# Linear attention layer: value tiles evicted by ScalarE, feature maps made by ScalarE and GpSimd

### What does this kernel compute?

```python
q = jnp.einsum('bld,ed->ble', x, Wq) + bq
k = jnp.einsum('bld,ed->ble', x, Wk) + bk
v = jnp.einsum('bld,ed->ble', x, Wv) + bv
phi_q = jax.nn.elu(q) + 1.0
phi_k = jax.nn.elu(k) + 1.0
...
kv_sum = jnp.cumsum(phi_k * v, axis=1)
context = (phi_q * kv_sum).reshape(B, L, D) * SCALE
return jnp.einsum('bld,ed->ble', context, Wo) + bo
```

### What was edited?

ScalarE now makes relu(-x) and relu(x) from the q and k tiles, then exp(-relu(-x)) in SBUF, which is min(exp(x), 1). It also copies the v tiles of the first three groups, with their bias, from PSUM to a new buffer `l_v`. GpSimd adds the two parts of the feature map. VectorE's product reads `l_v`; the last group's value tile is still read from PSUM by VectorE. GpSimd's bias additions and state additions are put in another order, with the first feature maps between them, and GpSimd negates the bias near the start of the kernel.

```diff
@@ -1691,12 +1691,14 @@
     k.l_xl = k.buffer("l_xl", 191.5 * KB, [P, NE, S], F32R)
     k.l_ctx = k.buffer("l_ctx", 86 * KB, [P, NE, S], F32)
     k.l_kv = k.buffer("l_kv", 102 * KB, [P, 2, S], F32)
+    k.l_v = k.buffer("l_v", 126 * KB, [P, NE - 1, S], F32)
     k.l_kv_sum = k.buffer("l_kv_sum", 106 * KB, [P, 2, S], F32)
     k.l_exp = k.buffer("l_exp", 44 * KB, [P, 2, 2, S], F32)
     k.l_relu = k.buffer("l_relu", 52 * KB, [P, 2, 2, S], F32)
     k.l_phi = k.buffer("l_phi", 177 * KB, [P, 2, 2, S], F32)
     k.l_out_bias = k.buffer("l_out_bias", 185 * KB, [P, E], F32)
     k.l_ones = k.buffer("l_ones", 42 * KB, [P, S], F32)
+    k.l_below_ok, k.l_exp_ok, k.l_product_ok = k.sems("l_below_ok", "l_exp_ok", "l_product_ok")
     (k.l_kv_ok, k.l_bias_in, k.l_out_bias_in, k.l_wo_in, k.l_w_hi_ok, k.l_w_lo_ok, k.l_ones_ok,
      k.l_xh_ok, k.l_x_bias_ok, k.l_phi_ok, k.l_sum_ok, k.l_ctx_ok) = k.sems(
         "l_kv_ok", "l_bias_in", "l_out_bias_in", "l_wo_in", "l_w_hi_ok", "l_w_lo_ok", "l_ones_ok", "l_xh_ok", "l_x_bias_ok", "l_phi_ok", "l_sum_ok", "l_ctx_ok")
@@ -1807,16 +1809,26 @@
         plan.wait_full(act, tag)
         if e >= 2:
             act.wait_ge(k.l_phi_ok, 2 * e - 3 + part)
-        bias = k.l_bias[:, part, e:e + 1]
-        nc.scalar.activation(k.l_exp[:, part, e % 2, :], plan.psum(tag), ACT.Exp, bias=bias)
-        plan.released(nc.scalar.activation(k.l_relu[:, part, e % 2, :], plan.psum(tag), ACT.Relu, bias=bias), tag)
+        below = k.l_exp[:, part, e % 2, :]
+        nc.scalar.activation(below, plan.psum(tag), ACT.Relu, scale=-1.0,
+                             bias=k.l_neg_bias[:, part, e:e + 1]).then_inc(k.l_below_ok, 1)
+        plan.released(nc.scalar.activation(k.l_relu[:, part, e % 2, :], plan.psum(tag), ACT.Relu,
+                                           bias=k.l_bias[:, part, e:e + 1]), tag)
+        act.wait_ge(k.l_below_ok, 2 * e + part + 1)
+        nc.scalar.activation(below, below, ACT.Exp, scale=-1.0).then_inc(k.l_exp_ok, 1)
 
     linear_input_high(k, act, NT - 1)
     act.wait_ge(k.l_w_lo_ok, NE)
     act.wait_ge(k.l_bias_in, 16)
+    act.wait_ge(k.l_neg_bias_ok, 1)
     for e in range(NE):
         for part in range(2):
             features(e, part)
+        if e < NE - 1:
+            tag = ("qkv", e, 2)
+            plan.wait_full(act, tag)
+            plan.released(nc.scalar.activation(k.l_v[:, e, :], plan.psum(tag), ACT.Identity,
+                                               bias=k.l_bias[:, 2, e:e + 1]), tag)
 
 
 
@@ -1838,21 +1850,12 @@
 def linear_vector(k, dve):
     nc, plan = k.nc, k.l_plan
 
-    def feature_maps(e):
-        for part in range(2):
-            tag = ("qkv", e, part)
-            plan.wait_released(dve, tag)
-            nc.vector.scalar_tensor_tensor(k.l_phi[:, part, e % 2, :], k.l_exp[:, part, e % 2, :], 1.0,
-                                           k.l_relu[:, part, e % 2, :], ALU.min, ALU.add).then_inc(k.l_phi_ok, 1)
-
     def context(e):
-        feature_maps(e)
-        tag = ("qkv", e, 2)
-        plan.wait_full(dve, tag)
+        plan.wait_released(dve, ("qkv", e, 2))
         dve.wait_ge(k.l_phi_ok, e * 2 + 2)
-        plan.released(nc.vector.scalar_tensor_tensor(k.l_kv[:, e % 2, :], plan.psum(tag), k.l_bias[:, 2, e:e + 1],
-                                                     k.l_phi[:, 1, e % 2, :], ALU.add, ALU.mult), tag)
-        plan.wait_released(dve, tag)
+        nc.vector.tensor_tensor(k.l_kv[:, e % 2, :], k.l_v[:, e, :], k.l_phi[:, 1, e % 2, :],
+                                ALU.mult).then_inc(k.l_product_ok, 1)
+        dve.wait_ge(k.l_product_ok, e + 1)
         nc.vector.tensor_tensor_scan(k.l_kv_sum[:, e % 2, :], k.l_ones[:], k.l_kv[:, e % 2, :], 0.0, ALU.mult,
                                      ALU.add).then_inc(k.l_sum_ok, 1)
         dve.wait_ge(k.l_sum_ok, e + 1)
@@ -1896,7 +1899,6 @@
     dve.wait_ge(k.l_bias_in, 16)
     for e in range(last):
         context(e)
-    feature_maps(last)
     plan.wait_full(dve, tag)
     dve.wait_ge(k.l_phi_ok, 2 * NE)
     last_product(0)
@@ -1925,6 +1927,15 @@
 def linear_gpsimd(k, pool):
     nc, plan = k.nc, k.l_plan
 
+    def feature_maps(e):
+        if e >= 2:
+            pool.wait_ge(k.l_ctx_ok, e - 1)
+        for part in range(2):
+            plan.wait_released(pool, ("qkv", e, part))
+            pool.wait_ge(k.l_exp_ok, 2 * e + part + 1)
+            nc.gpsimd.tensor_tensor(k.l_phi[:, part, e % 2, :], k.l_exp[:, part, e % 2, :],
+                                    k.l_relu[:, part, e % 2, :], ALU.add).then_inc(k.l_phi_ok, 1)
+
     def add_bias(tt):
         nc.gpsimd.tensor_tensor(k.x[:, tt, :], k.x[:, tt, :], k.l_out_bias[:], ALU.add).then_inc(k.l_x_bias_ok, 1)
 
@@ -1933,10 +1944,16 @@
     nc.gpsimd.memset(k.l_ones[:], 1.0).then_inc(k.l_ones_ok, 1)
     plan.wait_full(pool, ("xT3", NT - 1))
     pool.wait_ge(k.l_out_bias_in, 16)
-    for tt in range(NT):
-        add_bias(tt)
-    for n in range(DS - LATE, DS):
-        state_add(k, pool, n)
+    add_bias(0)
+    add_bias(1)
+    state_add(k, pool, DS - 3)
+    feature_maps(0)
+    state_add(k, pool, DS - 2)
+    add_bias(2)
+    add_bias(3)
+    state_add(k, pool, DS - 1)
+    for e in range(1, NE):
+        feature_maps(e)
     for tt in range(NT):
         norm_rstd(k, pool, 3, tt)
 
@@ -2252,6 +2269,8 @@
         k.f_sq_eps = keep("f_sq_eps", [P, NT], F32)
         k.f_inv_rms = keep("f_inv_rms", [P, NT], F32)
         k.l_bias = keep("l_bias", [P, 3, NE], F32)
+        k.l_neg_bias = keep("l_neg_bias", [P, 2, NE], F32)
+        k.l_neg_bias_ok, = k.sems("l_neg_bias_ok")
         k.psum = ctx.enter_context(nc.psum_tensor("psum", [P, 8, 512], F32))
         k.arena_size = (nc.sbuf_bytes_remaining - 64) // 64 * 64
         k.arena = (nc.sbuf_base + 63) // 64 * 64
@@ -2334,6 +2353,8 @@
             nc.gpsimd.memset(k.s_cut[:, 3:4], 1.0 + LN1P_CUT).then_inc(k.s_cut_ok, 1)
             nc.gpsimd.memset(k.s_cut[:, 4:5], ROOT / 4).then_inc(k.s_cut_ok, 1)
             nc.gpsimd.memset(k.s_cut[:, 5:6], HALF_SUM).then_inc(k.s_cut_ok, 1)
+            pool.wait_ge(k.l_bias_in, 16)
+            nc.gpsimd.tensor_scalar(k.l_neg_bias[:], k.l_bias[:, 0:2, :], -1.0, None, ALU.mult).then_inc(k.l_neg_bias_ok, 1)
             pool.wait_ge(k.mask_in, 16)
             nc.gpsimd.tensor_copy(k.mask_r[:], k.summed[:, 0, 0:P]).then_inc(k.consts_made, 1)
             pool.wait_ge(k.consts_made, CONSTS)
```

### What did one profiled run look like?

The page is one execution under the profiler, slowest core; times in us unless marked ns, Lnnn a source line. Parts: engine busy times, 40 slices in busy tenths (PEclk is TensorE's granted clock), DMA queues, the critical chain, the costliest instruction groups (busy, mean ns, idle before and its releaser), DMA issues.

```text
span 470.8 us, 6951 instructions; the slowest of 8 cores (465.4 to 470.8 us)
## 1 busy us (share of the span) xinstructions
PE 433.3 (92%) x2146; PEld 284.1 (60%) x2146; DVE 345.3 (73%) x483; ACT 235.8 (50%) x345; POOL 157.4 (33%) x150
## 2 busy tenths in 40 slices
PE   3899999999999999999999999998949957999995
PEld 2667798665654444743444444448738436999994
DVE  1835749898893886899999999986994685446443
ACT  3544454663473456779788885511403441353420
POOL 2042331433550123024565565676820143000001
PEclk9899999999999997999999999998979997999999
DMA  7800008431150010000035000000252004544301
GB/s 198 260 1 1 1 2 204 136 92 46 52 160 21 1 45 22 1 0 1 1 91 201 1 0 0 1 1 0 61 191 106 0 3 146 213 152 160 135 1 45
DMA packets 9940, 32.44 MB, mean 69 GB/s; under 512 B 1824, under 2 KB 2336, under 8 KB 8624
## 3 DMA queue, kind: packets, MB, share of 16 engines
q1 hardware_dynamic: 9904, 31.99, 21.6%
HBM read 31.46 MB, written 0.52 MB: 68 GB/s over the span
## 4 chain that ended last, share of the span: by engine, by line
PE 77%; DVE 10%; issue 4%; DMA 3%; ACT 2%; POOL 2%; SPq 1%; DVEq 0%; POOLq 0%; ACTq 0%
PE psum L1252 12%; PE psum L110 8%; PE psum L111 8%; PE psum L112 8%; PE psum L1268 8%; PE psum L591 4%; PE psum L1285 3%; DMA r_raw<-in_wqkv 3%; PE psum L478 3%; PE psum L1781 3%; PE psum L534 3%; PE psum L625 3%; PE psum L546 2%; DVE s_state L1476 2%; PE psum L630 2%
## 5 line engine op out<-in xcount | busy, mean ns | idle before, releaser
L1252 PE MATMUL psum<-f_xT,f_w 128*128 128x512 f32 (+2 forms) x208 | 79.0, 533 | 0.3 <-ACT f_xT L1343 0.3
L139 POOL TENSOR_TENSOR var_eps<-mean_var,ln_eps 128x1 f32<-128x1 f32 x20 | 9.0, 448 | 159.3 <-DVE mean_var L132 159.3
L1252 PEld LDWEIGHTS psum<-f_xT,f_w 128*128 128x128 f32 x208 | 36.1, 190 | 37.6 <-issue 37.1
L1616 POOL TENSOR_TENSOR s_decay<-s_decay,s_u 128x1024 f32<-128x1024 f32 x16 | 34.9, 2179 | 46.2 <-DVE s_state L1476 26.2
L1412 ACT ACTIVATE s_decay<-s_dt,s_a 128x512 f32<-128x512 f32 x60 | 38.4, 714 | 9.6 <-DVE s_state L1476 9.5
L1476 DVE TENSOR_TENSOR_SCAN s_state<-s_decay,s_state 128x1028 f32<-128x1028 f32 x16 | 40.2, 2514 | 1.0
L1268 PE MATMUL psum<-f_down,f_hT 128*128 128x512 f32 x88 | 39.6, 598 | 0.0
L110 PE MATMUL psum<-w_xl,w_hi 128*128 128x256 f32 x128 | 37.7, 294 | 0.9 <-DVE w_xl L2187 0.9
L111 PE MATMUL psum<-w_xh,w_lo 128*128 128x256 f32 x128 | 37.1, 290 | 0.0
L112 PE MATMUL psum<-w_xh,w_hi 128*128 128x256 f32 x128 | 37.1, 290 | 0.0
L1624 POOL TENSOR_TENSOR s_y<-s_y,s_state 128x1024 f32<-128x1024 f32 x16 | 35.2, 2197 | 4.8 <-DVE s_state L1486 3.8
(11 more groups left out here) (216 smaller groups left out, 1027.7 us busy)
## 6 DMA issues: line engine op xcount, KB each, us to landing
w_raw<-in_w_chunks SPq DMA_DIRECT2D x8, 1536.0 KB, 6.5
f_scales<-in_f_scales SPq DMA_DIRECT2D x17, 256.0 KB, 3.4
r_raw<-in_wqkv SPq DMA_DIRECT2D x3, 1024.0 KB, 11.1
l_raw<-in_l_w SPq DMA_DIRECT2D x4, 768.0 KB, 9.7
f_words<-in_f_words SPq DMA_DIRECT2D x4, 512.0 KB, 8.8
x<-in_x SPq DMA_DIRECT2D x4, 256.0 KB, 5.1
r_wo<-in_wout SPq DMA_DIRECT2D x1, 1024.0 KB, 11.0
l_wo<-in_l_wo SPq DMA_DIRECT2D x1, 1024.0 KB, 5.0
```

The source lines that it names most:

```text
L1252: done = nc.tensor.matmul(plan.psum((what, t))[:, tokens], k.f_w[:, col:col + P], k.f_xT[:, c, tokens], start=c == 0, stop=c == NE - 1)
L1616: k.nc.gpsimd.tensor_tensor(before, before, k.s_u[:, :, 0:BEFORE], ALU.mult).then_inc(k.s_weighed_ok, 1)
```

### How long did it take before?

| what | value |
|---|---|
| time of the two runs | 473.76 and 537.54 us (median 505.65) |
| time of the profiled execution | 472.42 us |
| its span, slowest core (all cores) | 470.8 us (465.4 to 470.8) |
| TensorE matmul busy | 433.3 us (92%) |
| VectorE busy | 345.3 us (73%) |
| ScalarE busy | 235.8 us (50%) |
| GpSimd busy | 157.4 us (33%) |
| chain that ended last | TensorE 77%, VectorE 10% |
| granted TensorE clock by core | 0.971 to 0.979 |

### What happened to the run time?

The kernel now needs 1.5% less time.

The kernel after the change takes 465.65 us (median of 9 runs, lowest 465.08), the kernel before 473.16 us (median of 8 runs, lowest 472.06). The ratio is 0.9845, with a 95% interval of 0.9831 to 0.9858: 7.3 us, or 1.5%, less. One run of each fell in a disturbed state of the chip (489.53 and 537.54 us) and is left out of the ratio.

The account below looks back on a forecast made before the run. TensorE was taken to bound the linear layer and the rest of the kernel. Removing the stall (6.5 us) and most of the slow restart (1.7 us), 8.2 us together, was to take 473 us to 465 us, range 461 to 472.

Parts of the forecast that it names:

- The stall and the slow restart: Linear layer: TensorE's 6.5 us idle for VectorE's first value product and 1.7 us of the half-clock restart go, 8.2 together.
- 4.5 us of work in 8.2 us of matmuls: Linear layer: ScalarE's work per group of matmuls, with added passes of about 0.7 us each, so it keeps up.
- some 3 us: Linear layer: ScalarE empties the value bank some 3 us after it is full.
- the early negation of the bias: GpSimd: costs under 0.5 us, since the bias lands about when the mask does.
- The output matmuls of the first three groups cover the last contexts, as TensorE covers them now: End of the linear layer: output matmuls of the first three groups keep TensorE busy while the last contexts are made.
- the last map: Linear layer: GpSimd's last feature map ends at about 358 us, where the value tile is full at 357.4.
- the last product: Linear layer: VectorE's last product starts near 358 us in place of 365.9.
- All behind the stage: After the linear layer: all that follows VectorE's last product, bound by TensorE, moves earlier with it.
- The way to a slower kernel: Linear layer: with every GpSimd addition at 3.3 us, the last six end at 365.5, the gain goes, time 478 us.

### Why was the prediction right, and the step that missed?

The main cause of the measured 7.3 us is the early release of one PSUM bank. Before, TensorE idled 6.5 us, until VectorE, behind its state scans and two feature maps, read the first value tile at 346.5 us; then it ran nine matmul steps in 3.8 us where nine take 2.1, at a granted clock of 0.50 for the first 3.5 us. After, ScalarE has the tile out at 333.2 us and the projections take 31.9 us in place of 40.3. With ScalarE's copy of the value tiles alone, and the maps left on VectorE, the projections took the same 31.9 us on all eight cores. The restart on the slowest core of the kernel before (the stretch, its length, busy us of TensorE matmuls, weight loads, VectorE, ScalarE and GpSimd, then granted clock, DMA share and GB/s):

```profile
347.40:350.90 3.50, 3.50 (x8) 2.78 (x9) 3.28 (x5) 0.00 (x0) 0.00 (x0) 0.50 0.82 277
```

- The stall and the slow restart were priced at 6.5 and 1.7 us, 8.2 together. Measured: 8.4 us of projections (40.3 to 31.9), 8.5 on the slowest core. This was right in mechanism and size.
- ScalarE was said to keep up with 4.5 us of work in 8.2 us of matmuls. It did: it idled 2.1 and 0.9 us between tiles, waiting for TensorE. The value banks came free faster than the forecast "some 3 us" after they were full: 1.5 us for the first, 0.7 for the next two.
- GpSimd was said to lose under 0.5 us to the early negation of the bias. It took 0.24 us, and the copy of the mask behind it started 0.65 us later than before (22.85 against 22.20 us), which is a little more than forecast. The idle time that follows took it up: GpSimd's next addition started at 23.36 us, where the same core had it at 23.34 before.
- "The output matmuls of the first three groups cover the last contexts, as TensorE covers them now" was wrong, and it is the step that failed. I took the last map to end at 358 us and the last product to start there; they were 359.4 and 359.9, and context 2 was done at 359.9, when TensorE had waited 1.3 us for it (2.2 us on three cores). The output took 15.3 or 17.8 us in place of 13.7. I had looked only at the last group; the second group's maps stood on GpSimd behind 3.9 us of bias additions and a state addition. With these bias additions moved behind the maps, the output took 13.7 us on all cores and the kernel 464.8 us (on another chip). VectorE and GpSimd also slowed each other here, and the forecast gave no price to it on VectorE: the running sums took 2.1 us in place of 1.2. What share this had in the wait is not shown.
- All behind the stage was said to move with it. On the slowest core it did (14.5 and 76.6 us against 14.6 and 76.7). It is not as rigid as it was taken to be: after the change the piece from the last output matmul to the last sublayer (the gate) varies from 14.5 to 15.9 us from core to core, and its matmuls had a granted clock of 0.92 in a piece of 14.5 us and of 0.72 in one of 15.9 us (slowest core of the kernel with the value tiles alone). That is nearly as much as the missed 1.6 us. The kernel with the value tiles alone and the one with the bias additions last have a linear layer 1.6 us shorter than the whole change, and took 465.3 and 464.8 us, nearly the same as its 465.65: they ran on another chip, where their slowest cores came to the stage 1.5 to 1.8 us later and had gate pieces of 15.9 us.
- The time, 465.0 forecast and 465.65 measured, came out as close as it did because the cores that arrive last, and set the time, are among those that lose only 1.6 us in the output (8.5 - 1.6 = 6.9 us on the slowest core, and 0.4 us came from elsewhere). The cores that lose 4.1 us arrive 2.0 to 4.6 us before the others and have it to spare. Luck has a part in it too: all that follows the linear layer took 91.4 us on the slowest core before and 91.2 after, while over the cores of all kernels it took 89.2 to 92.8 (the two cores near 0.953 left out).
- The way to a slower kernel needed 3.3 us for each GpSimd addition. On the slowest core the maps took 1.3 us as a rule and 2.2 at most.

### What carries over to other kernels?

When TensorE waits for a bank, ask who reads it and what stands in front of that reader in its own queue: on the cores that arrive last, a 0.7 us copy of each value tile by an engine with time to spare was worth 8.5 us, while taking the maps off the late reader alone gave 5.9 us, and both together 6.9. When work moves to another engine, check every group's place in that engine's order, not just the last one's; a filler that can run later belongs behind what someone waits for. And where eight cores set one time, price the change on the cores that arrive last.

### What did the runs show of the hardware?

A pause of TensorE cost more than its length, and how much more went with the granted clock behind it. After 6.5 us of idle time the clock was 0.50 for 3.5 us, and the pause cost 8.2 to 8.5 us in all. After the 1.3 us wait of the output projection (slowest core of the whole change) it was 1.00, and the wait cost 1.6 us. After the 2.2 us wait on core 1 of the same kernel it fell, and the wait cost 4.1 us. So 0.8 us more of pause cost 2.5 us more. The stretches of core 1, in the same form as above:

```profile
352.90:356.70 3.80, 1.70 (x4) 0.39 (x3) 3.70 (x3) 3.65 (x2) 3.17 (x2) 1.00 0.36 149
356.70:361.00 4.30, 4.24 (x6) 1.82 (x7) 3.00 (x6) 0.59 (x2) 0.00 (x0) 0.60 0.01 2
357.70:359.70 2.00, 2.00 (x4) 0.94 (x3) 1.68 (x4) 0.00 (x0) 0.00 (x0) 0.50 0.00 0
361.00:370.70 9.70, 9.70 (x25) 4.32 (x24) 5.98 (x12) 1.90 (x4) 2.58 (x6) 1.00 0.00 0
```

The kernel with the feature maps moved, but the value tiles still read from PSUM by VectorE, shows the same. On four cores TensorE waited twice, 1.2 and 0.9 us, with the clock at 1.00 behind both (core 4), and the projections took 34.5 us, 2.6 more than without a wait. On the other four it waited once, 2.0 us, and they took 35.9, 4.0 more. The clock behind that single wait, on core 0:

```profile
340.70:342.70 2.00, 2.00 (x6) 1.57 (x5) 1.60 (x2) 0.00 (x0) 2.00 (x2) 0.50 0.00 0
```

The 0.60 is the mean of a stretch in which the clock stood at 0.50, 1.2 GHz, from 357.7 to 359.7 us at least, and at 1.00, 2.4 GHz, by its end. The Trainium skill, page "TensorE: Matmul & The Clock Gate", section "Part 1: The HAM clock gate", says that the gate has two states, 1.2 and 2.4 GHz, set by recent activity; the stretches at 0.50 and 1.00 agree.

VectorE's running sum of 128x512 took 1.22 us with GpSimd idle and 2.12 us beside its additions, the product of two SBUF tiles 0.68 us and up to 1.69, the context 0.69 and up to 1.53. In the kernel with the maps moved but not the value tiles, the product that reads its value tile from PSUM took 0.74 to 0.75 us all three times, twice while GpSimd was adding and once while it was idle. So the copy to SBUF made this product open to GpSimd:

```profile
L1856 DVE TENSOR_TENSOR l_kv<-l_v,l_phi x3: 684/1239/1690, 341.0 to 355.4; 128x512 f32<-128x512 f32 x3
```

```profile
L1852 DVE SCALAR_TENSOR_TENSOR l_kv<-psum,l_bias,l_phi x3: 741/744/750, 342.4 to 355.4; 128x512 f32<-128x512 f32 x3
```

The first fence is the view by tile of the whole change, the second that of the other kernel (count, shortest, median and longest ns). The Trainium skill, page "SBUF — State Buffer", section "Who interferes with whom", says that a VectorE instruction with two SBUF inputs contends with a GpSimd instruction that reads SBUF, and one with at most one SBUF input, outside the 2-port perf modes, doesn't. The two rows agree, 1.24 and 1.69 us against 0.74 and 0.75 beside GpSimd's additions.
